# Residual stage of a transformer layer: work moved between ScalarE, VectorE and GpSimd, and one barrier replaced by single waits

## What was changed

In stage 2 the eviction of q goes from VectorE (`tensor_scalar`) to ScalarE (`activation` with a scale). In stage 5 ScalarE rescales 4 head blocks instead of 7 and VectorE 12 instead of 9; VectorE adds the first 1024 elements of each tile and GpSimd the other 1024, where GpSimd added all 2048. The barrier between stages 4 and 5 is taken away; the load of `wr` no longer waits for anything of stage 4, and the first two tiles of stage 5 wait on the last head's transposes, eviction and reciprocal instead.

```diff
@@ -466,7 +466,7 @@
             if hc == 1:
                 wait(Rt, cS, nqw_val[EC - 1])
             if hc >= 4:
-                wait(Rt, cV, q_evac_val[hc - 4])
+                wait(Rt, cS, q_evac_val[hc - 4])
             for half in range(2):
                 for ec in range(EC):
                     if hc == 0 and half == 0:
@@ -485,11 +485,11 @@
                                      W2T3[:, ec, hc * 128:(hc + 1) * 128],
                                      nqT3[:, ec, half * 512:half * 512 + 512],
                                      start=(ec == 0), stop=(ec == EC - 1)))
-            wait(Rv, cT, t1)
-            t2 = cV.tick()
-            Rv(lambda En, hc=hc, pq=pq:
-               En.tensor_scalar(qT[:, hc * 1024:(hc + 1) * 1024], pq, bvec[:], None,
-                                ALU.mult).then_inc(cV.h, 1))
+            wait(Rs, cT, t1)
+            t2 = cS.tick()
+            Rs(lambda En, hc=hc, pq=pq:
+               En.activation(qT[:, hc * 1024:(hc + 1) * 1024], pq, AF.Identity,
+                             scale=bvec[:]).then_inc(cS.h, 1))
             q_evac_val[hc] = t2
         barrier()
 
@@ -664,15 +664,13 @@
             dst3 = A3[:, :, h * 128:(h + 1) * 128]
             Rs(lambda En, d=dst3, s=src3: En.activation(d, s, AF.Copy).then_inc(cS.h, 1))
             aevac_val[h] = t9
-        barrier()
+        f_t_last = t8
 
         x1nT = bfv(O_X1NT, 16384)
         x1nT3 = x1nT.rearrange("p (hc t) -> p hc t", t=T)
         wrrep = f32v(O_WRREP, 2048)
-        wait(Ry, bar, bar.n)
         dma(Ry, dC, wrrep, wr_d)
         dc_wr = dC.n
-        wait(Rg, bar, bar.n)
         g_ld = [None] * NT
         p1val = [None] * NT
         p1sval = [None] * NT
@@ -692,6 +690,8 @@
 
         def G_load(j):
             xre = f32v(O_XRE[j % 2], 2048)
+            if j < 2:
+                wait(Ry, cT, f_t_last)
             if j >= 2:
                 wait(Ry, cS, xaval[j - 2])
             dma(Ry, sA[j % 2], xre, x_d[j])
@@ -701,8 +701,11 @@
             xre = f32v(O_XRE[j % 2], 2048)
             xar = f32v(O_XA[j % 2], 2048)
             wait(Rs, sA[j % 2], g_ld[j])
+            if j < 2:
+                wait(Rs, cT, f_t_last)
             if j >= 2:
                 wait(Rs, cG, adv_g[j - 2])
+                wait(Rs, cV, adv_v[j - 2])
             t = cS.tick()
             Rs(lambda En, xar=xar, xre=xre, j=j:
                En.activation(xar, xre, AF.Identity, scale=a1s[:, j:j + 1],
@@ -711,9 +714,13 @@
 
         def G_P1(j):
             t0 = f32v(O_T0[j % 2], 2048)
+            if j < 2:
+                wait(Rv, cT, f_t_last)
+                wait(Rv, cS, aevac_val[H - 1])
+                wait(Rv, cV, recip_val[H - 1])
             if j >= 2:
                 wait(Rv, cS, sq1val[j - 2])
-            for hh in range(7, H):
+            for hh in range(4, H):
                 if hh == H - 1:
                     t = cV.tick()
                     Rv(lambda En, j=j, hh=hh, t0=t0:
@@ -731,10 +738,12 @@
 
         def G_P1s(j):
             t0 = f32v(O_T0[j % 2], 2048)
+            if j < 2:
+                wait(Rs, cV, recip_val[H - 1])
             if j >= 2:
                 wait(Rs, cV, t3val[j - 2])
-            for hh in range(7):
-                if hh == 6:
+            for hh in range(4):
+                if hh == 3:
                     t = ss.tick()
                     Rs(lambda En, j=j, hh=hh, t0=t0:
                        En.activation(t0[:, hh * 128:(hh + 1) * 128],
@@ -792,20 +803,32 @@
             t3r = f32v(O_T3[j % 2], 2048)
             xar = f32v(O_XA[j % 2], 2048)
             x1t = f32v(O_X1[j % 2], 2048)
+            if j >= 2:
+                wait(Rv, cS, x1nval[j - 2])
+                wait(Rv, dX[j % 2], dxval[j - 2])
+            wait(Rv, cV, t3val[j])
+            t = cV.tick()
+            Rv(lambda En, x1t=x1t, t3r=t3r, xar=xar:
+               En.tensor_add(x1t[:, 0:1024], t3r[:, 0:1024],
+                             xar[:, 0:1024]).then_inc(cV.h, 1))
+            adv_v[j] = t
             wait(Rg, cV, t3val[j])
             wait(Rg, cS, xaval[j])
+            if j < 2:
+                wait(Rg, cT, f_t_last)
             if j >= 2:
                 wait(Rg, cV, bnval[j - 2])
                 wait(Rg, cS, x1nval[j - 2])
                 wait(Rg, dX[j % 2], dxval[j - 2])
             t = cG.tick()
             Rg(lambda En, x1t=x1t, t3r=t3r, xar=xar:
-               En.tensor_add(x1t, t3r, xar).then_inc(cG.h, 1))
+               En.tensor_add(x1t[:, 1024:2048], t3r[:, 1024:2048],
+                             xar[:, 1024:2048]).then_inc(cG.h, 1))
             adv_g[j] = t
-            adv_v[j] = t
 
         def G_SP(j):
             x1t = f32v(O_X1[j % 2], 2048)
+            wait(Ry, cV, adv_v[j])
             wait(Ry, cG, adv_g[j])
             dma(Ry, dX[j % 2], x1sp_d[j], x1t)
             dxval[j] = dX[j % 2].n
@@ -815,6 +838,7 @@
             W = 32 + j * 16
             ST = 176 + (j % 2) * 24
             wait(Rv, cG, adv_g[j])
+            wait(Rv, cV, adv_v[j])
             for i in range(4):
                 if i == 3:
                     t = vv.tick()
@@ -852,7 +876,7 @@
             wait(Rs, ss, t)
             if j >= 2:
                 wait(Rs, cT, tr2_val[j - 2])
-            wait(Rs, cG, adv_g[j])
+            wait(Rs, cV, adv_v[j])
             t = cS.tick()
             Rs(lambda En, x1n=x1n, x1t=x1t, W=W:
                En.activation(x1n, x1t, AF.Identity, scale=wrk[:, W + 10:W + 11],
```

## The program it belongs to

```python
def layer(x):                     # x: (8192 tokens, 2048)
    n = layernorm(x)
    q = rms_norm(n) @ W_in.T      # 16 heads of 128, then @ W_q.T per head
    k, v = patterns @ W_k.T, patterns @ W_v.T      # 1024 patterns per head
    attn = softmax(q * sigmoid(beta) @ k.T) @ v
    x1 = x + rms_norm(attn) * norm_retrieved_w + n
    m = layernorm(x1)
    fuse = silu(m @ w_gate * s_gate) * (m @ w_up * s_up)
    return x1 + fuse @ w_down * s_down
```

## The kernel as it stood

| what | value |
|---|---|
| two timed runs | 2144.3 and 2404.91 us, median 2274.6 us |
| the profiled execution's own time | 2132.23 us |
| its span on the slowest core | 2130.7 us (cores from 2103.7 to 2130.7 us) |
| TensorE busy (matmul) | 1802.2 us, 85% of the span |
| ScalarE busy | 622.8 us, 29% |
| VectorE busy | 217.0 us, 10% |
| GpSimd busy | 186.9 us, 9% |
| chain that ended last | PE 79%, ACT 8%, DMA 5%, DVE 4%, issue 3%, POOL 1% |

### One profiled run, no edit

The page is one execution under the profiler, slowest core; times in us unless marked ns, Lnnn a source line. Parts: engine busy times, 40 slices in busy tenths (PEclk is TensorE's granted clock), DMA queues, the critical chain, the costliest instruction groups (busy, mean ns, idle before and its releaser), DMA issues.

```text
span 2130.7 us, 20599 instructions; the slowest of 8 cores (2103.7 to 2130.7 us)
## 1 busy us (share of the span) xinstructions
PE 1802.2 (85%) x8489; PEld 839.4 (39%) x8489; DVE 217.0 (10%) x432; ACT 622.8 (29%) x613; POOL 186.9 (9%) x239
## 2 busy tenths in 40 slices
PE   3489778888801699999999999999997979899795
PEld 2434333444301344444444444444443434334342
DVE  3301000000046100000000000000000020100202
ACT  4730365565556111111111111111113212222120
POOL 3200110000023100000000000000000010000101
PEclk8679878888855799999999999999998989999898
DMA  9600310000053222222122222222213131221301
GB/s 281 198 1 1 103 56 0 1 1 1 1 197 118 79 79 79 80 79 73 66 80 79 79 79 79 70 69 80 79 60 104 40 104 40 77 67 35 108 20 60
DMA packets 42370, 154.67 MB, mean 73 GB/s; under 512 B 6181, under 2 KB 6182, under 8 KB 36902
## 3 DMA queue, kind: packets, MB, share of 16 engines
q0 software_dynamic: 23984, 84.00, 11.6%
q1 hardware_dynamic: 18294, 69.35, 10.1%
HBM read 103.10 MB, written 16.78 MB: 56 GB/s over the span
## 4 chain that ended last, share of the span: by engine, by line
PE 79%; ACT 8%; DMA 5%; DVE 4%; issue 3%; POOL 1%; SPq 0%; DVEq 0%; ACTq 0%; POOLq 0%
PE PS L943 21%; PE PS L958 20%; PE PS L1083 19%; PE PS L484 5%; PE PS L578 3%; PE PS L593 3%; DMA out<-arena 2%; ACT arena L622 2%; PE PS L642 1%; DMA arena<-patT 1%; PE PS L615 1%; PE PS L609 1%; ACT arena L332 1%; ACT arena L404 1%; ACT arena L461 1%
## 5 line engine op out<-in xcount | busy, mean ns | idle before, releaser
L1083 PE MATMUL PS<-arena 128*128 128x512 bf16 x1956 | 448.4, 384 | 48.8 <-DVE arena L1022 39.2
L943 PE MATMUL PS<-arena 128*128 128x512 bf16 x2048 | 454.6, 380 | 5.5 <-DMA arena<-wu 5.5
L958 PE MATMUL PS<-arena 128*128 128x512 bf16 x1984 | 438.7, 379 | 0.0
L1083 PEld LDWEIGHTS PS<-arena 128*128 128x128 bf16 x1956 | 192.6, 99 | 289.5 <-issue 65.0
L943 PEld LDWEIGHTS PS<-arena 128*128 128x128 bf16 x2048 | 200.8, 98 | 248.6 <-issue 8.3
L958 PEld LDWEIGHTS PS<-arena 128*128 128x128 bf16 x1984 | 194.2, 98 | 234.0
L967 ACT ACTIVATE arena<-PS,sgc_s 128x1024 bf16<-128x1024 f32 x64 | 71.4, 1115 | 735.5 <-PE PS L952 735.5
L1050 ACT ACTIVATE arena<-arena 128x2048 bf16<-128x2048 int8 x64 | 121.6, 1908 | 342.2 <-PE PS L1072 333.3
L622 ACT ACTIVATE arena<-PS 128x1024 bf16<-128x1024 f32 x128 | 129.3, 1024 | 64.1 <-PE PS L609 64.1
L975 DVE TENSOR_TENSOR arena<-arena 128x1024 bf16<-128x1024 bf16 x64 | 44.3, 692 | 850.8 <-ACT arena L970 850.8
L484 PE MATMUL PS<-arena 128*128 128x512 bf16 x496 | 117.0, 389 | 8.2 <-ACT arena L461 8.2
(11 more groups left out here) (109 smaller groups left out, 931.6 us busy)
## 6 DMA issues: line engine op xcount, KB each, us to landing
arena<-wg POOLq DMA_DIRECT2D x64, 512.0 KB, 3.5
arena<-wu POOLq DMA_DIRECT2D x64, 512.0 KB, 4.2
arena<-win SPq DMA_DIRECT2D x16, 1024.0 KB, 7.6
arena<-x SPq DMA_DIRECT2D x16, 1024.0 KB, 8.7
arena<-wd SPq DMA_DIRECT2D x64, 256.0 KB, 2.7
arena<-patT SPq DMA_DIRECT2D x16, 512.0 KB, 3.8
x1sp<-arena SPq DMA_DIRECT2D x8, 1024.0 KB, 3.9
arena<-x1sp POOLq DMA_DIRECT2D x32, 256.0 KB, 5.1
```

The source lines that it names most:

```text
L943: En.matmul(PG[:, half * 512:half * 512 + 512], wgb[:, hc * 128:(hc + 1) * 128], x1nT3[:, hc, half * 512:half * 512 + 512], start=(hc == 0 ...
L958: En.matmul(PU2[:, half * 512:half * 512 + 512], wub[:, hc * 128:(hc + 1) * 128], x1nT3[:, hc, half * 512:half * 512 + 512], start=(hc == ...
L1083: En.matmul(PS[:, j * 512:(j + 1) * 512], fuse3[:, ic, j * 128:(j + 1) * 128], wdb[:, c * 512:(c + 1) * 512], start=(ic == 0), stop=(ic == ...
```

## Timing with the edit

Change in run time: -0.57%.

The changed kernel took 2127.26 us, the median of 27 runs, and the kernel before 2139.86 us, the median of 26. Over the undisturbed runs (the medians hold a few disturbed ones on both sides) the ratio is 0.9943, 95% interval 0.9929 to 0.9958: 12.2 us less, between 9.0 and 15.2 us.

The account below looks back on a forecast made before the run. In stage 5, about 126 us, TensorE nearly always waits for the vector engines. Savings of 6 us (ring), 4.5 us (ends), 5.5 us (first load) and nothing (eviction) sum to 16 us: 2123 us, range 2104 to 2146.

Parts of the forecast that it names:

- the ring: Stage 5, tiles passing ScalarE, VectorE, ScalarE: period 13.23 us, three rescales fewer on ScalarE save 0.9 us a round, 6 us.
- the ends: Stage 5, first and last tile: halving GpSimd's addition saves 2.2 us each time, 4.5 us together.
- The earlier start: Stage 5's first x load: 4 us less with wr loaded during the heads, 1.5 us without the barrier; 5.5 us.
- The rescales: Stage 5: ScalarE's fall from seven to four, 0.9 us a round, 6 us; VectorE's 11 us should just fit.
- The halved addition: Stage 5: GpSimd's addition is on the chain only for first and last tile; halving saves 4.5 us together.
- The half of an addition: Stage 5, GpSimd: halving its 4.51 us addition saves 2.2 us each time; VectorE's half takes about 1.2 us.
- The eviction of q: Query eviction on ScalarE instead of VectorE: hidden behind matmuls but for the last one, worth nothing.
- The rival: Whole kernel: one hundredth less clock, additions slowing each other, no ring gain: about 2150 us; over 2% slower had chance 0.03.

## Afterwards

### Why the prediction was right, and where its terms were wrong

The prediction was 2123 us, a gain of 16 us, from a shorter ring, two shorter ends and an earlier start of the residual stage. The kernel took 2127.26 us, a gain of 12.2 us (9.0 to 15.2), inside the stated range of 2104 to 2146 us. The three sources were the right ones, but their sum was some 4 us too large, and that it came this near is in part luck: the ring and the ends were priced one by one at 10.5 us, and together they gave 6.5 us.

**Main cause.** Between the attention and the feed-forward network TensorE waits for a pipeline of ScalarE, VectorE and GpSimd, and this stage went from 125.92 to 115.11 us (mean of eight cores). 4.55 us of the 10.8 us come from the earlier start: with the barrier and the wr load behind it put back alone the stage took 119.66 us. The others come from the moved rescales (the divisions of a head block by its softmax sum) and the halved addition together: behind the first pass of ScalarE the stage took 116.11 us with neither, 115.13 us with the halved addition alone, 114.83 us with the moved rescales alone and 109.44 us with both. Together they brought the period of the pipeline, the distance from one tile to the next, from 13.21 to 12.51 us and shortened its ends.

**The earlier start: right, a little too large.** The prediction gave it 5.5 us, 4 us for the 1 MB wr load in front of x and 1.5 us for the barrier. With only the wr load put in front of x again, the stage lost 3.56 us; the barrier adds 1.0 us. The prediction read one core, whose first load took 9.33 us; the eight cores before took 6.8 to 9.8 us.

**The rescales: the size was nearly right, the condition was missing.** The prediction held that three rescales fewer on ScalarE shorten the ring by 0.9 us in each of seven rounds, 6 us. The rescales in the chain did shrink from 1.75 to 0.88 us, and with the old split put back alone the period rose from 12.51 to 13.33 us and the stage by 5.5 us. But the prediction took ScalarE's ring for the only one. It checked that VectorE's work, some 11 us, fits into the period, and left out that VectorE also waits in each round for GpSimd's addition. There was a second ring close behind: statistics, rescales and RMS pass on VectorE, then the addition on GpSimd, and back to the statistics. With twelve rescales on VectorE and the whole addition of 4.5 us on GpSimd its period was 13.07 us, and ScalarE had dropped out of the chain. The moved rescales alone would have been worth 1.3 us. Of the 0.87 us that three rescales are worth in a round 0.70 us arrived. 0.12 us of the difference came with the split of the addition: with seven rescales on ScalarE the period was 13.21 us with the whole addition and 13.33 us with the halved one.

**The halved addition: the reason was wrong.** The prediction said that the addition is on the chain only for the first and the last tile and gave its halving 2.2 us at each end, 4.5 us. In the kernel before that reading of the chain is true, but it doesn't price the change. At the ends it brought less: for the first tile GpSimd's half took 3.27 us instead of 4.52 us, and 0.7 us of it went back because VectorE now does three more rescales ahead of that tile's RMS pass (twelve take 2.4 us there where nine took 1.8 us). For the last tile the statistics start 6.64 us after the end of the statistics of the tile before, where it was 7.4 us; VectorE now evicts the other tile's transposes first. Alone the halving is worth 1.0 us. Its real worth is that it takes the second ring out of the way of the rescales: undone by itself it cost 5.2 us of the stage. The sum came out near the truth although two of its terms belonged to one another.

**The half of an addition: mis-sized.** 4.51 us was halved to 2.25 us; it measured 3.18 us. With VectorE made to add after GpSimd and not beside it, the same half took 2.34 us. So the two engines' additions hardly overlap; GpSimd's record only begins early, and ends 2.2 us after VectorE's. The Trainium skill, "SBUF — State Buffer", section "Who interferes with whom", says that a VectorE instruction with two SBUF inputs contends with a GpSimd instruction that reads SBUF, and that the ports they share are an exclusive lock, on which the later one fully blocks. These traces agree but for 0.14 us: GpSimd, which started later, ended 2.20 us after VectorE's 1.23 us were over, where its half alone took 2.34 us; no run has GpSimd start first. In the rounds the blocked time should cost nothing, an estimate: 13.07 us less what the addition became shorter (4.51 to 3.18 us) leaves the ring of VectorE and GpSimd 11.7 us, under the 12.51 us of ScalarE's. VectorE has about 1.5 us of idle time in front of each round's small RMS operations, waiting for ScalarE's squares.

**The eviction of q: right.** The prediction gave it nothing. From the start of the last matmul of that stage (235.29 us before, 235.72 us after) to the barrier (237.05 and 237.40 us) it saved 0.08 us. No run undid it alone.

**The rival.** The prediction's way to a slower kernel, one hundredth less clock and a ring that gains nothing, did not come: the slowest core's granted clock was 0.900 before and 0.903 after. Of the slowing of the two additions GpSimd's half came true (3.18 instead of 2.34 us), VectorE's stayed at 1.23 us, and the period still fell by 0.70 us.

**What stays open.** Each part that was put back alone cost the whole kernel more than its stage: 7.9 against 4.55 us for the barrier with the wr load, 4.5 against 3.56 us for the wr load, 9.0 against 5.2 us for the whole addition and 11.1 against 5.5 us for the old split of the rescales. The whole-kernel figures have intervals several us wide, so most of this may be scatter. But with the old split the kernel took 0.9995 of the time before (0.9981 to 1.0009), at most 4.1 us less, while its stage was 5.4 us shorter than before; what was lost outside the stage was not found. So the shares above are shown for the stage and not for the whole kernel. VectorE's statistics start some 0.08 us later behind the reciprocal than before, where one more wait stands; whether the wait is the cause was not tested.

### What to carry to other kernels

Where several engines hand tiles round in a ring, look for the second longest ring before pricing a move, and add what the move puts into it. Two changes that are each worth about 1 us can be worth over 6 us together, so test them alone and together: undoing one only shows what it is worth beside the other. A large load that nothing needs yet, issued in front of the one that all wait for, can be a cheaper thing to move than work: here it was a third of the stage's gain.

### What the runs showed that was not expected

GpSimd's addition of 128x1024 f32 elements took 2.34 us alone and 3.18 us with VectorE's addition beside it, while VectorE's took 1.23 us either way: GpSimd, which started 0.2 to 0.3 us later, bore the wait, and the profile counts that wait as GpSimd's busy time. The first load of 1 MB took between 4.7 and 6.9 us on the eight cores of one execution when nothing stood in front of it, and between 6.8 and 9.8 us behind another 1 MB.
